# GpSimd takes VectorE's token normalisations and the spiking recurrence of three batches

**Profiler page.** One profiled execution on the slowest core, in us unless ns is written; L12 is line 12 of the kernel. 1 busy time (PEld: TensorE's weight loads), 2 busy tenths in 40 slices (PEclk: granted clock), 3 DMA queues, 4 the chain that ended last, 5 costly groups with the idle time before them and its releaser, 6 DMA issues.

```text
span 525.9 us, 9604 instructions
## 1 busy us (share of the span) xinstructions
PE 423.7 (81%) x3621; PEld 176.0 (33%) x3621; DVE 370.4 (70%) x827; ACT 292.5 (56%) x610; POOL 228.0 (43%) x335
## 2 busy tenths in 40 slices
PE   4407979978897989799988889679979889988582
PEld 2203435535452533123444333122222313232341
DVE  3407577568775798697686878799997798955225
ACT  2200656756663456578757455558768657678220
POOL 6940692692178118801851369400870230006005
PEclk9755899989997689799989878899999979899767
DMA  3490152081028001900360006200270000000000
GB/s 89 68 112 18 51 99 32 14 110 24 2 48 97 2 2 37 106 2 2 64 60 2 2 1 109 35 2 2 46 78 1 2 2 21 2 1 2 20 0 21
DMA packets 18966, 18.23 MB, mean 35 GB/s; under 512 B 8376, under 2 KB 15752, under 8 KB 18920
## 3 DMA queue, kind: packets, MB, share of 16 engines
q0 software_dynamic: 9440, 13.04, 18.2%
q1 hardware_dynamic: 9480, 4.57, 4.5%
HBM read 3.59 MB, written 1.05 MB: 9 GB/s over the span
## 4 chain that ended last, share of the span: by engine, by line
PE 42%; DVE 25%; POOL 11%; DMA 8%; ACT 8%; issue 4%; SPq 1%; POOLq 0%; DVEq 0%; ACTq 0%
DVE row_max L902 16%; PE heads_bank L815 11%; PE bank_dve L751 7%; DMA q_stack<-max_rows 5%; ACT probs L1101 4%; POOL k_stack L512 4%; PE bank_act L733 4%; PE bank_act L663 3%; PE bank_act L699 3%; POOL q_stack L512 3%; DMA k_stack<-parts_k 2%; PE bank_act L630 2%; PE bank_dve L635 2%; PE bank_act L685 2%; PE bank_dve L770 2%
## 5 line engine op out<-in xcount | busy, mean ns | idle before, releaser
L902 DVE TENSOR_REDUCE row_max<-bank_dve 128x1 f32<-128x512 f32 (+2 forms) x448 | 268.6, 645 | 93.5 <-PE bank_dve L770 59.4
L1101 ACT ACTIVATE probs<-bank_act 128x512 f32<-128x512 f32 (+1 forms) x448 | 225.5, 575 | 119.8 <-PE bank_act L770 64.9
L751 PE MATMUL bank_dve<-k_stack,q_stack 48*128 48x512 bf16 (+3 forms) x512 | 163.2, 373 | 42.9 <-DVE row_max L902 21.9
L733 PE MATMUL bank_act<-q_stack,k_stack 50*128 50x512 bf16 (+3 forms) x512 | 143.3, 369 | 19.6 <-DMA q_stack<-max_rows 18.2
L815 PE MATMUL heads_bank<-probs,v_ones 128*18 128x512 f32 (+3 forms) x1024 | 125.4, 562 | 0.2 <-ACT probs L1101 0.2
L751 PEld LDWEIGHTS bank_dve<-k_stack,q_stack 48*128 48x128 bf16 x512 | 44.7, 96 | 186.7 <-DVE row_max L902 130.0
L770 PE MATMUL bank_act<-mask_kq,pick 64*128 64x128 bf16 (+1 forms) x512 | 55.8, 216 | 0.0
L770 PE MATMUL bank_dve<-mask_qk,pick 64*128 64x64 bf16 (+1 forms) x512 | 54.2, 217 | 0.0
L512 POOL DMA_DIRECT2D k_stack<-parts_k x96 | 53.5, 565 | 1.0 <-issue 0.6
L733 PEld LDWEIGHTS bank_act<-q_stack,k_stack 50*128 50x128 bf16 x512 | 39.1, 97 | 39.7 <-DMA q_stack<-max_rows 20.0
L532 POOL TENSOR_TENSOR rest<-full_q,parts_q 128x512 f32<-128x512 f32 x8 | 9.2, 1154 | 91.2 <-ACT full_q L1141 53.3
(11 more groups left out here) (180 smaller groups left out, 434.9 us busy)
## 6 DMA issues: line engine op xcount, KB each, us to landing
k_stack<-parts_k POOLq DMA_DIRECT2D x96, 64.0 KB, 4.6
q_stack<-parts_q POOLq DMA_DIRECT2D x84, 64.0 KB, 3.6
x_normed<-in_L_attn_x_dram SPq DMA_DIRECT2D x4, 256.0 KB, 2.8
x_added<-in_L_attn_x_dram SPq DMA_DIRECT2D x4, 256.0 KB, 3.5
q_stack<-max_rows SPq DMA_DIRECT2D x64, 4.0 KB
out_dram<-result SPq DMA_DIRECT2D x4, 256.0 KB, 2.3
q_stack<-parts_q SPq DMA_DIRECT2D x12, 64.0 KB
v_bias<-in_L_attn_wv_b_dram POOLq DMA_DIRECT2D x4, 64.0 KB, 9.3
```

The lines of the kernel that those rows point to most:

```text
L733: return pe.matmul(bank_of(("E", slot, t))[:, k * width:(k + 1) * width], k_stack[n][lo:lo + ROWS, pair, kb * P:(kb + 1) * P], q_stack[n][ ...
L751: return pe.matmul(bank_of(("M", slot, u))[:, k * width:(k + 1) * width], q_stack[n][lo:lo + MAX_ROW, pair, qb * P:(qb + 1) * P], k_stack[ ...
L902: dve.tensor_reduce(to, scores, AX_X, ALU.max).then_inc(dve_read, 1)
L1101: act.activation(probs[slot % P_RING][:, begin:begin + len(js) * width], act_bank(use)[:, 0:len(js) * width], ACT.Exp).then_inc(act_read, 1)
```

**Starting point.**

- time, median of 3 runs: 529.67 us (528.16 to 529.97)
- the profiled execution's own time: 527.76 us
- its span: 525.9 us
- TensorE busy: 423.7 us (81%)
- VectorE busy: 370.4 us (70%), of it row_max 268.6
- ScalarE busy: 292.5 us (56%)
- GpSimd busy: 228.0 us (43%)
- between 400 and 440 us: TensorE 35.18, VectorE 31.13, ScalarE 26.59, GpSimd 7.48 us busy
- first spikes of batches 0, 1 and 2 begin at: 293.51, 414.28 and 475.86 us
- last spikes of batches 0 and 1 begin at: 312.12 and 428.13 us
- first count on TensorE (batch 0) begins at: 315.1 us

**Reference program.**

```python
x = x + L0_attn(layernorm(x))      # causal, 16 heads of 8
x = x + L0_ffn(layernorm(x))       # int4 weight plus a low-rank term
x = x + L1_attn(layernorm(x))      # circulant projections, not causal, 16 heads of 8
x = x + L1_ffn(layernorm(x))       # spiking, below

# L1_ffn: y is the drive, five steps, the result is the mean of the spikes
h = square(relu(x @ W_fc.T)); y = h @ W_proj.T; mem = 0
for _ in range(5):
    reset = (mem - 1.0 > 0)
    mem = 0.9 * mem + y - reset * 1.0
    spk = (mem - 1.0 > 0)          # all spk are summed, divided by 5
```

**Change tried.** For all normalisations but those of layer 0's batches 0 and 1 and the last of batch 3, the four scalings of a run move from VectorE to GpSimd, right behind the reciprocal deviation that GpSimd computes anyway. For the e chains of batches 0, 1 and 2 GpSimd computes decay and fire as well: a decay is now a multiplication and an addition in two instructions with a wait between, a fire is the stored spikes less the decayed potential. Batch 3's recurrence stays as it was. The places in the order are unchanged.

```diff
@@ -364,6 +365,9 @@
 
         def last_spike(step, batch):
             return batch == BATCHES - 1 and step == f"spike{STEPS}"
+
+        def normalised_by_vector(k, batch):
+            return k == "q" and batch < 2 or k == "e" and batch == BATCHES - 1
 
         def act_bank(use):
             return act_banks[ACT_AT[use] % ACT_BANKS]
@@ -504,6 +508,16 @@
                 pool.wait_ge(eps_added[k], run + 1)
                 pool.tensor_tensor(rstd[k][:], var_eps[k][:], minus_half[:], ALU.pow).then_inc(rstd_ready[k], 1)
 
+            def normalise(k, x, run, turn):
+
+                pool.wait_ge(rstd_ready[k], run + 1)
+                if run > 0:
+                    pool.wait_ge(act_full, ACT_AT[turn[:2] + (run - 1,)] + 1)
+                for b in range(BLOCKS):
+                    last = pool.tensor_scalar(normed[k][:, b, :], x[:, b, :], mean_var[k][:, b, 0:1], rstd[k][:, b:b + 1],
+                                              ALU.subtract, ALU.mult)
+                last.then_inc(normed_ready[k], 1)
+
             def load(t, number, part):
                 n = number % 2
                 stack, loaded = (q_stack if t == "q" else k_stack)[n], (q_loaded if t == "q" else k_loaded)[n]
@@ -549,6 +563,8 @@
                     load_stack(chain, step[-2], int(step[-1]), n)
                 elif (chain, step) in (("q", "norm"), ("m", "norm")):
                     inverse_std(chain, n)
+                    if not normalised_by_vector(chain, n):
+                        normalise(chain, x_normed[n % 2] if chain == "q" else x1, n, (chain, "turn"))
                 elif (chain, step) == ("m", "add"):
                     phase = PHASES.index((0, n))
                     pool.wait_ge(dve_read, DVE_AT[("heads", 2 * (phase + 1) - 1)] + 1)
@@ -560,12 +576,32 @@
                     pool.tensor_tensor(x1_biased[:], x1[:], rows_of(linear_bias), ALU.add).then_inc(x1_biased_ready, 1)
                 elif (chain, step) == ("m", "linear"):
                     inverse_std("m2", n)
+                    normalise("m2", x2, n, ("m", "turn2"))
                 elif (chain, step) == ("m", "keep"):
                     if n > 1:
                         pool.wait_ge(dve_read, DVE_AT[("e", "out", n - 2)] + 1)
                     pool.tensor_tensor(x2_biased[n % 2][:], x2[:], rows_of(out_bias), ALU.add).then_inc(x2_biased_ready, 1)
                 elif (chain, step) == ("e", "out"):
                     inverse_std("e", n)
+                    if not normalised_by_vector("e", n):
+                        normalise("e", x3, n, ("e", "turn2"))
+                elif chain == "e" and step[:-1] == "decay" and n < BATCHES - 1:
+                    k = int(step[-1])
+                    last, sign = (drive, 1.0) if k == 2 else (membranes[(k - 1) % 2], -1.0)
+                    if k == 2:
+                        pool.wait_ge(act_read, ACT_AT[("e", "drive1", n)] + 1)
+                    else:
+                        pool.wait_ge(membrane_ready, n * (STEPS - 1) + k - 2)
+                    pool.tensor_scalar(decayed[:], last[:], sign * DECAY, 0.0, ALU.mult, ALU.add).then_inc(decaying, 1)
+                    pool.wait_ge(decaying, n * (STEPS - 1) + k - 1)
+                    pool.tensor_tensor(decayed[:], decayed[:], drive[:], ALU.add).then_inc(decay_ready, 1)
+                elif chain == "e" and step[:-1] == "fire" and n < BATCHES - 1:
+
+                    k = int(step[-1])
+                    pool.wait_ge(spike_ready, n * STEPS + k - 1)
+                    pool.wait_ge(decay_ready, n * (STEPS - 1) + k - 1)
+                    pool.tensor_tensor(membranes[k % 2][:], spikes[:, k - 2, :], decayed[:], ALU.subtract
+                                       ).then_inc(membrane_ready, 1)
                 elif chain == "e" and step.startswith("spike") and not last_spike(step, n):
                     k = int(step[-1])
                     if k == 1:
...
                 elif (chain, step) == ("q", "scale"):
-                    normalise("q", x_normed[n % 2], n)
+                    if normalised_by_vector("q", n):
+                        normalise("q", x_normed[n % 2], n)
...
-                elif (chain, step) == ("m", "scale"):
-                    normalise("m", x1, n)
...
-                elif (chain, step) == ("m", "scale2"):
-                    normalise("m2", x2, n)
...
                 elif (chain, step) == ("e", "scale2"):
-                    normalise("e", x3, n)
+                    if normalised_by_vector("e", n):
+                        normalise("e", x3, n)
...
-                elif chain == "e" and step[:-1] == "decay":
+                elif chain == "e" and step[:-1] == "decay" and n == BATCHES - 1:
...
-                elif chain == "e" and step[:-1] == "fire":
+                elif chain == "e" and step[:-1] == "fire" and n == BATCHES - 1:
```

More of the change, by code:

```diff
@@ L356, in build_program @@
         relu_ready, hidden_ready = sem("relu_ready"), sem("hidden_ready")
+        decaying = sem("decaying")
         spike_ready, decay_ready = sem("spike_ready"), sem("decay_ready")
```

**Outcome.** Change in run time: +3.2%.

The changed kernel took 545.64 us (543.67 to 546.14, four runs) against 529.82 us, a ratio of 1.0324 with a 95% interval of 1.0279 to 1.0369: 15.8 us slower. The profiled execution has a span of 543.5 us against 525.9, 17.6 us more.

What follows compares the result with a forecast made beforehand. The prediction took TensorE as nearly full mid-span with VectorE close behind, and TensorE's last products as waiting for batch 2's count. It summed 529.7 - 6 + 9.5 + 3 + 1 = 537 us, 80% range 526 to 546.

Steps and rivals of the forecast that it cites:

- The direction: Whole kernel: slower by over 0.3% at chance 0.75, within 0.3% at 0.08, faster by over 0.3% at 0.17.
- The length of the recurrence on GpSimd: Batches 0 to 2: four steps and first spikes take about 22 us on GpSimd, 25 in batch 0 with the q split.
- How much later this makes the counts of the three batches: TensorE's spike sums in batches 0, 1 and 2 come later, adding 3, 1 and 9.5 us to the path.
- The price of the recurrence: Decay and fire on GpSimd in batches 0 to 2: only the later counts were charged, 3, 1 and 9.5 us.
- The 6 us of gain for scalings moved off VectorE: 52 scalings free about 16 us of VectorE; 6 counted, since TensorE waits for VectorE only part of the time.
- Thirteen places with more than a slot of slack on GpSimd: The 52 moved scalings were said to lie where GpSimd has more than a slot to spare.
- The strongest case for a faster kernel: VectorE paces nearly everywhere: 16 us of scalings and some 5 of recurrence come off, 9.5 paid, 518 us; faster: chance 0.17.

**Why the prediction was wrong, and where it was right.**

The main cause of the slowdown: TensorE works in a fixed order, and its step that sums a batch's spikes, the count, now stands waiting for GpSimd, which needs 21 us for a recurrence that VectorE and GpSimd had shared. The three waits are 8.2, 6.8 and 8.9 us long, 23.9 in all, where the same steps had waited for nothing. With these steps three slots later in two of the batches, and all work left on GpSimd, the kernel took 528.5 us for 545.6; with only batch 2's recurrence shared by both engines again it took 534.9. With the recurrence moved and the scalings not, it took 548.4 us against 529.3.

The direction was right, and so was this mechanism, but 537 us were forecast and 545.6 measured, a loss of 15.8 us for 7.3.

- **The length of the recurrence on GpSimd, forecast as 22 us, and as 25 in batch 0.** Right: 21.1 us in batch 2 and 24.3 in batch 0. The instruction costs taken from neighbouring GpSimd work held: multiplication 0.62, addition 1.27, spikes 1.49, fire 1.16.
- **How much later this makes the counts of the three batches, forecast as 3, 1 and 9.5 us.** Right: from GpSimd's first instruction to the count it took 2.9, 1.7 and 9.1 us more than before, 13.7 in all. The forecast's own figures for batch 1, 22 us against 20, give 2 and not 1. TensorE came to the counts of batches 0 and 1 some 5 us sooner after the start of the recurrence than before and stood those 5 us as well, so VectorE's relief inside a recurrence became a longer wait, as the prediction said of these two batches.
- **The price of the recurrence, entered as these 13.5 us alone.** This is the step that failed: what follows a wait was put at nothing. With the recurrence moved and all scalings left on VectorE, the kernel lost 19.0 us by the medians (548.35 against 529.33; a ratio of 1.0415, at the least 1.0345). The changed kernel took 21.5 us more than a kernel that moves the scalings alone (524.17). Stretch by stretch against the profiled execution of that kernel, it loses 13.8 us inside the three recurrences, 0.4 ahead of them, and 7.8 behind the three counts (3.3, 2.8 and 1.7), where TensorE ran at the lower clock at first. The kernel with the recurrence alone, against the kernel before, shows 14.1 us inside them and about 6.5 behind; another 4.1 us lie ahead of batch 0's recurrence, where both do the same work, so that single traces are good to a few us only.
- **The 6 us of gain for scalings moved off VectorE.** Too large, but the smaller miss. Moved alone they gave 2.6 us by the ratio (0.3 to 5.0) and 5.2 by the medians. Beside the moved recurrence they still gave about 3: 545.6 us against 548.4 without them.
- **"Thirteen places with more than a slot of slack on GpSimd".** Wrong in one place, and never costed: a scaling takes 0.79 us on GpSimd, a run of four 3.1 us against 1.1. Where two runs follow each other behind a queue of loads, between slots 70 and 74 of 128, TensorE stood 1.3 and 2.7 us for the tokens, and its clock fell behind the second wait. A lead of 5.2 us was lost there. The kernel with the scalings alone loses its lead at the same place and has it back by slot 102, while behind the waits at the counts the changed kernel gets less of it back.

So the recurrence cost 19.0 us where 13.5 were entered, and the scalings gave some 3 us beside it where 6 were entered.

The clock shows best behind batch 1's count. In the 6.8 us ahead of this count TensorE ran no matmul; the granted clock was 0.50 in the 6.1 us behind it and 0.61 in the next 7.7, where the same stretch had 1.00 before. These are the windows of the changed kernel around that count: bounds in us, busy time by engine with the number of instructions, granted clock.

```profile
core 0: us, PE busy (x) PEld busy (x) DVE busy (x) ACT busy (x) POOL busy (x), PEclk, DMA share, GB/s
424.00:431.10 7.10, 6.37 (x42) 1.26 (x42) 7.03 (x13) 5.61 (x12) 6.68 (x6) 1.00 0.01 3
431.10:437.92 6.82, 0.00 (x0) 0.03 (x1) 0.36 (x1) 0.00 (x0) 6.14 (x6) 0.64 0.00 0
437.92:444.00 6.08, 6.08 (x36) 2.55 (x36) 3.18 (x5) 2.06 (x4) 0.00 (x0) 0.50 0.15 44
444.00:451.70 7.70, 7.58 (x41) 2.11 (x37) 5.23 (x12) 4.54 (x10) 0.00 (x0) 0.61 0.00 0
```

And the stretch behind the same count in the kernel before:

```profile
433.88:443.80 9.92, 8.90 (x77) 2.96 (x73) 8.59 (x18) 6.53 (x13) 0.00 (x0) 1.00 0.09 26
```

The level of 0.50 is 1.2 GHz of 2.4. The Trainium skill, in its page "TensorE: Matmul & The Clock Gate" (Part 1), says that the throttled state is the default and that activity releases it; the trace agrees, with 1.00 ahead of the wait and 0.50 behind it.

What this costs differs between executions. Behind batch 1's count the changed kernel fell from 4.0 to 7.9 us late within three slots. A kernel with the same code up to batch 2's recurrence had the same wait there, 6.84 us, but a granted clock of 0.56 in the first 4.0 us behind it and 1.00 in the next 6.0; it fell behind by only 1.0 us in these slots. Behind batch 2's count the changed kernel lost 1.7 us, which did not occur with that batch's recurrence on VectorE. That all of the 7.8 us behind the counts are the clock's is not shown: no run held the clock while keeping the waits.

The strongest case for a faster kernel was that VectorE sets the pace nearly everywhere, so that 518 us come out. Part of its premise holds: TensorE's waits for row maxima fell from 21.9 to 13.3 us. But inside the recurrences the same move had set a later time for the count. With the counts of batches 0 and 1 three slots later the kernel took 528.5 us, as much as before the change, though batch 2's count still waited 8.9 us. There VectorE's relief was worth as much as the wait that was left.

**What to carry to other kernels.**

When a dependent chain moves to an idle engine, compare its whole length on that engine with the distance between its first input and its consumer in the consumer's own order; the idle share of the engine does not show it. What the move gains between the chain's start and its end is lost in the wait unless the consumer is moved too: here the two chains whose consumer was moved three slots later no longer held it up, though all their work stayed where it was. A wait of TensorE should be costed with the slow clock behind it, not by its length alone: here 1.0 to 3.9 us more were lost right behind a wait of 6.8 us.

**What the runs showed of the hardware.**

- On GpSimd, one-input instructions of 128x512 elements differ by their operation: 0.62 us for a multiplication with an addition, 1.49 us for a comparison that writes bf16 (VectorE: 0.575 us). VectorE's one-input instruction of the same size, which reads PSUM, took 0.69. A 128x128 scaling with two per-partition operands took 0.79 us (VectorE: 0.37). Additions of two tensors took 1.27 us (VectorE: 0.69). The Trainium skill, in "GPSIMD Engine Reference" (section 4.1, Engine selection), puts two-input work at about half VectorE's speed and one-input work at roughly line rate. The trace agrees on the former (1.8 times) and on the multiplication, and not on the comparison (2.6 times) and the scaling (2.1 times).
- Of GpSimd's additions in the recurrence, three in batch 1 took 1.26 to 1.29 us beside a VectorE that was busy 14.39 of 14.46 us, mostly with row maxima out of PSUM, and four in batch 2 took 1.26 to 1.28 us beside an idle one. In these seven instructions no contention between the two engines is seen.
